# Attention: one L tile of each round inverted through the product of its two heads

### What does this kernel compute?

```python
q, k = elu(q) + 1, elu(k) + 1               # 16 heads of 8
rot_q, rot_k = apply_rope(q), apply_rope(k)
attn_num   = einsum('bhid,bhjd->bhij', rot_q, rot_k)
attn_denom = einsum('bhid,bhjd->bhij', q, k)
out = einsum('bhij,bhjd->bhid', attn_num / attn_denom, v)
return merge_heads(out) @ w_out + b_out
```

### What does the change do?

In 14 of the 16 rounds (n = 2 to 15) the L tile of the first turn is inverted like an M tile. VectorE copies both its heads (1,024 columns) out of PSUM and multiplies them; ScalarE leaves out its logarithm of both heads in that turn and, in the next turn, takes the logarithm of this extra product and exponentiates it together with that turn's own product; GpSimd multiplies both heads with the inverse product, swapped. The tile is used by TensorE four turns after its own instead of two. Both halves of a round's projection are now issued in the third turn of the following round, and GpSimd's value products of a round are made in other turns.

```diff
+EXTRA = [n * ROUND_TURNS for n in range(2, ROUNDS)]
+EXTRA_PRODUCT, EXTRA_SLOTS = L_SLOTS * 3, 2
...
-PROJECT_AT = {divmod((n + 1) * ROUND_TURNS + PROJECT_TURN + 2 * half, ROUND_TURNS): (n, half)
-              for n in range(PAIRS - 1) for half in range(2)}
...
+PROJECT_AT = {(1, 3): [(0, 0)], (2, 1): [(0, 1)]}
+for n in range(1, PAIRS - 1):
+    PROJECT_AT[n + 1, 2] = [(n, 0), (n, 1)]
...
     def l_score(self, pe, k):
-        if k >= 1:
+        if k - 1 in EXTRA:
+
+            pe.wait_ge(self.extra_ready, EXTRA.index(k - 1) + 1)
+        elif k >= 1:
+
+            pe.wait_ge(self.l_logs, LOGS_TO[k - 1])
...
+    def extra_product_log(self, act, k):
+
+        act.wait_ge(self.extra_ready, EXTRA.index(k) + 1)
+        self.nc.scalar.activation(self.extra_product, self.extra_product, ACT.Ln).then_inc(self.extra_log, 1)
...
     def invert(self, act, k):
...
+        if k - 1 in EXTRA:
+
+
+            act.wait_ge(self.extra_log, EXTRA.index(k - 1) + 1)
+            own = k % L_SLOTS * 3 + M_PRODUCT
+            r = self.r_l_all[:, own:EXTRA_PRODUCT + 1:EXTRA_PRODUCT - own, :]
+            self.nc.scalar.activation(r, r, ACT.Exp, scale=-1.0).then_inc(self.inverted, 1)
+            return
...
+    def copy_extra(self, dve, k):
+
+        x = EXTRA.index(k)
+        dve.wait_ge(self.l_scores, k + 1)
...
+        self.nc.vector.tensor_copy(self.extra[:, x % EXTRA_SLOTS], self.ps_l[:]).then_inc(self.extra_copied, 1)
+
+    def multiply_extra(self, dve, k):
+
+        x = EXTRA.index(k)
+        dve.wait_ge(self.extra_copied, x + 1)
...
+        self.nc.vector.tensor_tensor(self.extra_product, self.extra[:, x % EXTRA_SLOTS, 1, :], self.ps_l[:, 0, :],
+                                     ALU.mult).then_inc(self.extra_ready, 1)
...
+    def invert_extra(self, pool, k):
+
+        x = EXTRA.index(k)
+        pool.wait_ge(self.inverted, k + 2)
+        r = self.extra[:, x % EXTRA_SLOTS]
+        self.nc.gpsimd.tensor_tensor(r, r, bc(self.extra_product, 1, [P, 2, BLK]), ALU.mult
+                                     ).then_inc(self.extra_inverted, 1)
...
+            if k - ROUND_TURNS in EXTRA:
+                att.use_extra(pe, k - ROUND_TURNS)
             if k >= LAG:
                 att.use_m(pe, k - LAG)
-                att.use_l(pe, k - LAG)
...
+                if k - LAG not in EXTRA:
+                    att.use_l(pe, k - LAG)
...
                 att.m_log(act, k)
-                att.l_log(act, k)
+                if k not in EXTRA:
+                    att.l_log(act, k)
+                if k - 1 in EXTRA:
+                    att.extra_product_log(act, k - 1)
                 att.invert(act, k)
...
             if k + 2 < len(TURNS):
                 att.copy_second(dve, k + 2)
+            if k + 1 in EXTRA:
+                att.copy_extra(dve, k + 1)
+                att.multiply_extra(dve, k + 1)
```

More of the change, by code:

```diff
@@ L138, with use_order @@
 L_HEADS, M_PRODUCT = slice(0, 2), 2
+EXTRA = [n * ROUND_TURNS for n in range(2, ROUNDS)]
+EXTRA_PRODUCT, EXTRA_SLOTS = L_SLOTS * 3, 2
+def use_order():
+    order = []
+    for k in range(len(TURNS) + LAG):
+        if k - ROUND_TURNS in EXTRA:
+            order.append((k - ROUND_TURNS, 1))
+        if k >= LAG:
+            order.append((k - LAG, 0))
+            if k - LAG not in EXTRA:
+                order.append((k - LAG, 1))
+    return order
+USED_IN = {step: n + 1 for n, step in enumerate(use_order())}
+LOGS_TO = [sum(1 for m in range(k + 1) if m not in EXTRA) for k in range(ROUNDS * ROUND_TURNS)]
 IDLE_START, IDLE_PROJECT, IDLE_USES = 14, 2, 3
@@ L149 @@
 CONSTANTS_AT = (4, 0)
-PROJECT_AT = {divmod((n + 1) * ROUND_TURNS + PROJECT_TURN + 2 * half, ROUND_TURNS): (n, half)
-              for n in range(PAIRS - 1) for half in range(2)}
[L155 to L158, removed]
+PROJECT_AT = {(1, 3): [(0, 0)], (2, 1): [(0, 1)]}
+for n in range(1, PAIRS - 1):
+    PROJECT_AT[n + 1, 2] = [(n, 0), (n, 1)]
+for n in range(PAIRS, ROUNDS - 2, 2):
+    r = PAIRS + 4 + (n - PAIRS) // 2
+    PROJECT_AT[r, 0], PROJECT_AT[r, 1], PROJECT_AT[r, 2] = [(n, 0)], [(n, 1)], [(n + 1, 0), (n + 1, 1)]
+PROJECT_AT[ROUNDS - 1, 2] = [(ROUNDS - 2, 0), (ROUNDS - 2, 1)]
 LAST_PAIR_AT, LAST_PAIR_COPY_AT = (PAIRS, PROJECT_TURN), (PAIRS, 2)
@@ L227, in hybrid_kernel @@
                 f = Experts(nc, sb_right, sem, ffn, x, ident, eps, len(later))
+                attention.place_extra(sb_right)
                 attend_a(nc, block, attention, later, f)
@@ L324, in __init__ @@
         self.kv = sb("kv", [P, PAIRS, 2, SEQ_TILES, KV])
-        self.r_l = sb("r_l", [P, L_SLOTS, 3, BLK])
+        self.r_l_all = sb("r_l", [P, L_SLOTS * 3 + 1, BLK])
+        self.r_l = self.r_l_all[:, 0:EXTRA_PRODUCT, :].rearrange("p (s c) n -> p s c n", c=3)
+        self.extra_product = self.r_l_all[:, EXTRA_PRODUCT, :]
         self.r_m = sb("r_m", [P, M_SLOTS, 2, BLK])
@@ L338, in __init__ @@
         self.first_inverted, self.second_inverted = sem("first_inverted"), sem("second_inverted")
+        self.extra_ready, self.extra_log, self.extra_inverted = sem("extra_ready"), sem("extra_log"), sem("extra_inverted")
+        self.extra_copied = sem("extra_copied")
         self.used, self.bias_added = sem("used"), sem("bias_added")
@@ L344, in __init__, with place_extra @@
         self.q_sin_ready = sem("q_sin_ready")
-    @staticmethod
-    def used_in(k, a):
-        return 2 * k + a + 1
+    def place_extra(self, sb):
+        self.extra = sb("extra", [P, EXTRA_SLOTS, 2, BLK])
     def score_pair(self, pe, n, j, out):
@@ L375, in l_score @@
     def l_score(self, pe, k):
-        if k >= 1:
-            pe.wait_ge(self.l_logs, k)
+        if k - 1 in EXTRA:
+            pe.wait_ge(self.extra_ready, EXTRA.index(k - 1) + 1)
+        elif k >= 1:
+            pe.wait_ge(self.l_logs, LOGS_TO[k - 1])
         n, i = TURNS[k]
@@ L421, in use_l, with use_extra @@
         self.use(pe, n, 2 * i + 1, self.r_l[:, (k + 1) % L_SLOTS, L_HEADS])
+    def use_extra(self, pe, k):
+        n, i = TURNS[k]
+        pe.wait_ge(self.extra_inverted, EXTRA.index(k) + 1)
+        self.use(pe, n, 2 * i + 1, self.extra[:, EXTRA.index(k) % EXTRA_SLOTS, ::-1])
     def project(self, pe, f, n, half):
@@ L463, in l_log @@
         if k >= L_SLOTS:
-            act.wait_ge(self.used, self.used_in(k - L_SLOTS, 1))
+            act.wait_ge(self.used, USED_IN[k - L_SLOTS, 1])
         self.nc.scalar.activation(self.r_l[:, (k + 1) % L_SLOTS, L_HEADS], self.ps_l[:], ACT.Ln).then_inc(self.l_logs, 1)
@@ L477, in invert @@
             act.wait_ge(self.product_log, k + 1)
+        if k - 1 in EXTRA:
[4 more added lines that the diff above has]
+            return
         if k >= 1:
-            act.wait_ge(self.l_logs, k)
+            act.wait_ge(self.l_logs, LOGS_TO[k - 1])
         r = self.r_l[:, k % L_SLOTS, (0 if k >= 1 else M_PRODUCT):(3 if k < len(TURNS) else M_PRODUCT)]
@@ L488, in copy_second @@
         if k >= M_SLOTS:
-            dve.wait_ge(self.used, self.used_in(k - M_SLOTS, 0))
+            dve.wait_ge(self.used, USED_IN[k - M_SLOTS, 0])
         self.nc.vector.tensor_copy(self.r_m[:, k % M_SLOTS, 0, :], self.ps_second[:]).then_inc(self.second_copied, 1)
@@ L506, in invert_second @@
                                      self.ps_first[:, k % M_BANKS, :], ALU.mult).then_inc(self.second_inverted, 1)
+    def copy_extra(self, dve, k):
+        x = EXTRA.index(k)
+        dve.wait_ge(self.l_scores, k + 1)
+        if x >= EXTRA_SLOTS:
+            dve.wait_ge(self.used, USED_IN[EXTRA[x - EXTRA_SLOTS], 1])
+        else:
+            dve.wait_ge(self.stacks.rqT_ready, BLOCKS)
+        self.nc.vector.tensor_copy(self.extra[:, x % EXTRA_SLOTS], self.ps_l[:]).then_inc(self.extra_copied, 1)
+    def multiply_extra(self, dve, k):
+        x = EXTRA.index(k)
+        dve.wait_ge(self.extra_copied, x + 1)
+        if x >= 1:
+            dve.wait_ge(self.extra_inverted, x)
+        self.nc.vector.tensor_tensor(self.extra_product, self.extra[:, x % EXTRA_SLOTS, 1, :], self.ps_l[:, 0, :],
+                                     ALU.mult).then_inc(self.extra_ready, 1)
     def rotate(self, dve, n):
@@ L549, in invert_first @@
         self.nc.gpsimd.tensor_tensor(r, r, self.product[:, k % L_SLOTS, :], ALU.mult).then_inc(self.first_inverted, 1)
+    def invert_extra(self, pool, k):
[4 more added lines that the diff above has]
+                                     ).then_inc(self.extra_inverted, 1)
+PRODUCT_PIECES = ((0, 1), (), (2,), (3,))
 BEGIN_TURNS = {"act": 3, "dve": 4, "pool": 4, "pe": 4}
@@ L1030, in _ @@
                     att.products(pool, 1, piece)
-            if k >= BEGIN_TURNS["pool"] and i < att.KV_PIECES and n + 1 < PAIRS:
-                att.products(pool, n + 1, i)
+            if k - 1 in EXTRA:
+                att.invert_extra(pool, k - 1)
+            if k >= BEGIN_TURNS["pool"] and n + 1 < PAIRS:
+                for piece in PRODUCT_PIECES[i] if n * ROUND_TURNS in EXTRA else (i,):
+                    att.products(pool, n + 1, piece)
```

(10 more changed lines are left out.)

### What did one profiled run look like?

The page is one execution under the profiler, slowest core; times in us unless marked ns, Lnnn a source line. Parts: engine busy times, 40 slices in busy tenths (PEclk is TensorE's granted clock), DMA queues, the critical chain, the costliest instruction groups (busy, mean ns, idle before and its releaser), DMA issues. The chain is left out here.

```text
span 310.0 us, 4566 instructions; the slowest of 8 cores (306.0 to 310.0 us)
## 1 busy us (share of the span) xinstructions
PE 287.1 (93%) x1472; PEld 122.4 (39%) x1472; DVE 229.8 (74%) x539; ACT 238.5 (77%) x315; POOL 122.5 (40%) x119
## 2 busy tenths in 40 slices
PE   7799789999899999998899999999999998789995
PEld 2243222222223222422232333225446996444565
DVE  4886957876787777888967888894689487865743
ACT  2795959999999999999999999993876004502950
POOL 0034786766676684444434444441544011000000
PEclk9995979999999999999999999999999999999999
DMA  6887528914474320320320320300000000000000
GB/s 124 171 240 181 97 52 240 246 44 96 50 210 86 57 26 8 36 26 8 37 34 0 36 33 2 37 0 0 2 0 0 2 1 0 2 0 1 1 2 34
DMA packets 15680, 17.22 MB, mean 56 GB/s; under 512 B 2292, under 2 KB 12040, under 8 KB 15656
## 3 DMA queue, kind: packets, MB, share of 16 engines
q1 hardware_dynamic: 15656, 16.93, 27.1%
HBM read 8.67 MB, written 4.06 MB: 41 GB/s over the span
## 5 line engine op out<-in xcount | busy, mean ns | idle before, releaser
L549 POOL TENSOR_TENSOR r_m<-r_m,r_l 128x512 f32<-128x512 f32 x64 | 81.9, 1280 | 82.1 <-ACT r_l L481 82.1
L481 ACT ACTIVATE r_l<-r_l 128x1536 f32<-128x1536 f32 (+2 forms) x65 | 98.4, 1515 | 0.0
L406 PE MATMUL ps_g<-r_m,kv 128*64 128x512 f32 x256 | 69.8, 622 | 9.7 <-DVE gq L515 7.2
L466 ACT ACTIVATE r_l<-ps_l 128x1024 f32<-128x1024 f32 x64 | 68.4, 1069 | 2.5 <-PE ps_l L371 2.5
L406 PE MATMUL ps_g<-r_l,kv 128*64 128x512 f32 x256 | 67.1, 600 | 0.0
L505 DVE TENSOR_TENSOR r_m<-r_l,ps_first 128x512 f32<-128x512 f32 x64 | 43.9, 686 | 30.1 <-ACT r_l L481 29.7
L491 DVE COPY r_m<-ps_second 128x512 f32<-128x512 f32 x64 | 43.8, 684 | 5.4 <-PE ps_second L371 5.4
L499 DVE TENSOR_TENSOR r_l<-r_m,ps_first 128x512 f32<-128x512 f32 x64 | 43.9, 686 | 1.9
L472 ACT ACTIVATE r_l<-r_l 128x512 f32<-128x512 f32 x64 | 43.5, 679 | 1.4 <-DVE r_l L499 1.4
L406 PEld LDWEIGHTS ps_g<-r_l,kv 128*64 128x64 f32 x256 | 19.1, 138 | 36.7 <-issue 27.4
L1459 PE MATMUL b_ps_u<-f_xnT,up 128*128 128x512 f32 x60 | 29.6, 609 | 0.1
(11 more groups left out here) (189 smaller groups left out, 311.3 us busy)
## 6 DMA issues: line engine op xcount, KB each, us to landing
rq_rep<-rqT SPq DMA_DIRECT2D x16, 256.0 KB, 4.4
qk_scr<-parts SPq DMA_DIRECT2D x2, 672.0 KB, 5.5
qk_st<-qk_scr SPq DMA_DIRECT2D x3, 384.0 KB, 7.7
qk_st<-qk_scr SPq DMA_DIRECT2D x2, 512.0 KB, 5.3
qk_st<-qk_scr SPq DMA_DIRECT2D x6, 128.0 KB, 3.4
qk_st<-qk_scr SPq DMA_DIRECT2D x3, 256.0 KB, 4.4
qk_scr<-parts SPq DMA_DIRECT2D x2, 384.0 KB, 8.7
qk_scr<-parts SPq DMA_DIRECT2D x2, 336.0 KB, 3.8
```

What stands on the lines that cost most here:

```text
L406: last = self.nc.tensor.matmul(self.ps_g[a * KV:(a + 1) * KV, :], self.kv[:, hp, a, j, :], r[:, a, :], start=j == 0, stop=j == SEQ_TILES - 1)
L466: self.nc.scalar.activation(self.r_l[:, (k + 1) % L_SLOTS, L_HEADS], self.ps_l[:], ACT.Ln).then_inc(self.l_logs, 1)
L481: self.nc.scalar.activation(r, r, ACT.Exp, scale=-1.0).then_inc(self.inverted, 1)
L549: self.nc.gpsimd.tensor_tensor(r, r, self.product[:, k % L_SLOTS, :], ALU.mult).then_inc(self.first_inverted, 1)
```

### What were the times without the change?

| | |
|---|---|
| time of the profiled execution | 311.77 us |
| span of its slowest core | 310.0 us |
| TensorE busy | 287.1 us (93%) |
| ScalarE busy | 238.5 us (77%) |
| VectorE busy | 229.8 us (74%) |
| GpSimd busy | 122.5 us (40%) |

### What did the forecast say?

ScalarE, busy 39.82 of 40 us, was taken to bound the attention loop; about +1.6 us a round over 14 rounds, +22 us, and another 1 us for routing led to 336 us, range 324 to 343.

### Faster or slower?

The edit cost 13.5% of the run time.

The kernel takes 357.54 us (median of 4 runs, 354.36 to 359.06) against 314.25 us before; the ratio is 1.135, 95% interval 1.119 to 1.150. It is slower by 43 us. In each of the four executions of the changed kernel, four to six of the eight cores show a mean granted clock of 0.91 or less, where the profiled execution before has 0.98 and more on all.

What follows compares the result with a forecast made beforehand.

Steps and rivals of the forecast that it cites:

- VectorE's queue turns ScalarE's gain into a wait: Attention loop: extra copy (1.2 us) and multiply (about 0.7) precede the multiply ScalarE needs; about +1.6 us a round.
- ScalarE's saved 0.90 us: First turn of 14 rounds: the dropped two-head logarithm, 0.90 us, only becomes part of a 2.3 us wait.
- forecast at about 0.36: Turn after the extra work: ScalarE gains 0.46 us, pays 0.52 and waits about 0.3 for its logarithm's drain.
- 22 us and 1 us: Loop's predicted loss: about +1.6 us a round over 14 rounds, +22 us, and another 1 us from routing.
- another 1 us where routing shares VectorE: Rounds in which routing also uses VectorE: a further loss of 1 us.
- TensorE's work as only reordered: TensorE: the change only reorders its work; no added time was forecast.
- the 0.84 us a round: ScalarE in the loop: its work falls by about 0.84 us a round, 12 us in all.
- the 0.47 us of slack: VectorE's queue: 0.47 us between the multiply's end and ScalarE's next product logarithm, leaving the chain 1.4 us longer.
- The strongest opposite case: VectorE does the extra copy and multiply inside ScalarE's exponential: about 303 us; not slower by over 2%: 0.05 and 0.04.
- The projection: TensorE: moving both projection halves to the third turn fits into the place of the moved use.

### Why was the prediction wrong in size, though right in its main mechanism?

**The main cause.** The change is slower because it moves an inversion off ScalarE, which was full, onto two engines that stand in the same chain. It costs 19.5 us for VectorE's longer queue in 14 rounds, 12.6 us for VectorE's small operations being held up while GpSimd inverts the extra tile, and 13.4 us behind the loop (102.8 to 116.2 us) with the lower granted clock that four cores have from round 14 to the end (of these, 12.6 us are the difference to a core at 0.98); the loop's fifth turn began 3.1 us earlier in this profiled execution, and the sum is 42.4 us, that of the spans (310.0 to 352.4 us). The first two terms are shown by runs that take them away. The third goes with the change in each of its four executions, but what sets it off is not known. The forecast was 336 us with a range of 324 to 343: it had the first loss, and of the other two almost nothing.

**Right: VectorE's queue turns ScalarE's gain into a wait.** The forecast was that ScalarE's saved 0.90 us would become a wait because VectorE does the extra copy and multiply ahead of the product that ScalarE needs, at about 1.6 us a round. Measured: a round grows from 11.18 to 12.62 us, 1.44 us, of which 1.11 us in the turn with the extra work, forecast at 1.4, and 0.32 us in the next, forecast at about 0.36. These two parts of the forecast add up to 1.76 us and not to its 1.6, so it was partly luck that the rate came so near; and 22 us and 1 us on top of 314.5 us make 337 us and more, not 336. What was mis-sized is the slack of VectorE's queue, as told below. With both VectorE operations cut from 512 to 32 columns (beside GpSimd's) the round falls to 11.12 us. With the product made ahead of the extra work the round takes 12.69 us, the wait having passed to the logarithm of both heads: this order is no better, and the length decides. Where GpSimd's extra operation is cut to 32 columns a head, the loop grows from 170.6 to 190.1 us (from the fifth turn to the last product's logarithm), which is 1.39 us for each of the 14 rounds.

**Wrong: "another 1 us where routing shares VectorE".** This term was sized as a queue only, with the small operations at the durations of the kernel before. They do not keep them. While GpSimd works on the 1,024-wide tile, a scan of 0.28 us takes 2.48 us and ends with GpSimd's operation. Over the loop this is 12.6 us: with GpSimd's extra operation cut to 32 columns a head and nothing else changed the loop is that much shorter and the kernel takes 332.56 us instead of 357.54. Moving only the normalisation and routing steps to the next turn, with all the work kept, brings 8.2 to 9.9 us of the loop back and gives 338.07 us. The 12.6 us also hold short stretches in which the clock falls to 0.50, its lower level of 1.2 GHz, behind TensorE's long gaps: on core 0 from 160.6 to 167.4 us, around the end of a gap of 3.26 us. On the three cores where this stretch is 6.8 us long round 11 takes 14.2 us, on the others 12.8 to 13.0 us. With GpSimd's operation narrow the late rounds have no such stretch. The Trainium skill, page "GPSIMD Engine Reference", section "Specifications", says that GpSimd shares its SBUF interfaces with VectorE and contends with VectorE instructions in a 2-port mode or with two SBUF inputs. The traces agree in what is held (the scan and the two-input operations on SBUF, up to 2.0 to 2.5 us for 0.2 to 0.3) and in what is not: the products, which read one input from PSUM, keep 0.67 to 0.69 us beside GpSimd.

**Wrong: the clock was left out.** The forecast counted TensorE's work as only reordered. In the profiled execution cores 0, 1, 6 and 7 are granted 0.81, between TensorE's two levels of 0.5 (1.2 GHz) and 1.0 (2.4 GHz), for the whole stretch behind the loop, where the kernel before has 0.99 to 1.00. Core 0 and core 3 leave the loop together and core 0 ends 12.6 us later. This step failed because the chain of the forecast ended with the loop: a stage that the change does not touch, in which TensorE is busy 94 of 103 us on core 3 and 99 on core 0, runs at the clock that it is granted. Is the low clock a consequence of the hold-ups? All 12 executions of the three kernels that keep the late hold-ups had at least two cores at a mean of 0.91 or less; of the 16 executions of the four kernels without them, or with most of them moved, 14 had no core below 0.968 and two had such cores. So the two go together. But with the product made ahead of the extra work, two cores fell to 0.81 at 56.5 us, long before the first late hold-up, and had the full clock back before the last stage; there the hold-ups cannot have started it. With the routing steps moved, a TensorE gap of 2.8 us was left on seven cores and brought no 0.81, where the gaps of the changed kernel reach 3.3 us and those of the kernel before, behind the loop's first turns, 1.4 us. What lowers the clock to 0.81 and what ends it stays open, and that the hold-ups cause it here is not shown. The Trainium skill, page "TensorE: Matmul & The Clock Gate", Part 1, tells of a limiter that takes a whole die to 13/16, or 0.81, of the clock; the level agrees with the rows here, the extent does not, since two cores of each die keep 0.96 to 0.97.

**Wrong, and only shown by the experiments: the 0.84 us a round that ScalarE would gain if nothing else moved, and the 0.47 us of slack.** The strongest opposite case, VectorE's queue hidden inside ScalarE's exponential, was priced at 303 us on the 0.84. With VectorE's and GpSimd's extra work cut to 32 columns a round still takes 11.12 us against 11.18, and the kernel 316.99 us, of which 2.9 us belong to two rounds that kept VectorE's full width. VectorE's three regular operations alone would let a turn be no shorter than 2.06 us (2.41 us less the 0.35 us that the narrow operations take; 3.91 us less 1.85 us for the whole change gives the same). Against the 2.80 us of a turn before that is a slack of 0.74 us. The forecast had read 0.47 us, the wait at the end of the queue alone. And the extra logarithm directly ahead of its exponential adds about 0.2 us (0.71 us from start to start, against 0.52 when another operation follows), so that the next turn is 0.32 us longer. Both measured rounds follow: 1.85 - 0.74 + 0.32 = 1.43 us, and 0.35 - 0.74 + 0.32 = -0.07 us. With VectorE's extra work free the gain would have been 0.42 us a round (an estimate from these numbers), half of the 0.84. The full busy share had hidden a second chain less than a microsecond behind.

**The projection.** Putting both halves into the third turn was taken as neutral; with them put back the rounds are the same within 0.02 us in rounds 3 to 8.

### What carries over to other kernels?

Before work is moved off a full engine, measure the slack of the chain that feeds it: here it was 0.74 us a turn, so a saving of 0.90 us could not be taken whole even for free, and 1.85 us of new work in that chain cost 1.44 us a round. The wait at the end of the queue, 0.47 us, understated it. Then ask of the engine that gets the work what runs at the same time on its neighbour: a GpSimd operation of 2.4 us can hold a 0.3 us VectorE operation on SBUF for its whole length, and moving such steps by one turn was worth 19 us here (357.54 to 338.07 us, the clock included). Look also at the stages behind the change: a later, untouched stage took 13.4 us longer at a clock of 0.81, and whether the change brought that clock has to be asked of several executions.

### What did the runs show of the hardware?

- A small VectorE operation on SBUF that meets a running GpSimd tensor operation is not slowed but held until that operation ends: a scan of 0.28 us took 2.48 us beside one of 2.38 us, a two-input operation of 0.22 us 1.12 us beside one of 1.27 us, and two normalising operations with one tensor input, 0.59 us together, 3.74 us. Reductions from 128x96 to 128x16 that started inside a GpSimd operation of 1.27 us kept their 0.24 us, and products with a PSUM input kept theirs.
- Who starts first decides: with GpSimd 0.01 us ahead VectorE's 0.22 us operation took 1.34 us; where the starts fell together it kept 0.22 us and GpSimd's operation took 1.37 instead of 1.27 us.
- The lower clock of 0.81 fell on two cores of each die in the profiled execution, at about 210 us, and lasted to the end of the kernel. With the product made ahead of the extra work it fell on two cores of one die from 56.5 to 215 us and was then gone.
- GpSimd's 1,024-wide multiply takes 2.38 us where its 512-wide one takes 1.28 us; VectorE's 1,024-wide copy from PSUM takes 1.21 us where the 512-wide one takes 0.68 us.
